# Moments of the expert gates on GpSimd instead of VectorE, in a decoder layer with written-out engine orders

## The chip, the cores and the metric

One core of one Trainium2 chip. The metric is the device time of one execution in microseconds, the median of the runs.

## The reference

A decoder layer on x of shape (16, 128, 128): 16 sequences of 128 tokens with 128 channels.

```python
x = x + rwkv_time_mixing(layernorm(x))        # projections key, value, receptance; a scan over tokens; wo
x = x + cross_attention(layernorm(x), ctx)    # 16 heads of 8, 77 context rows of 96
x = x + moe(layernorm(x))                     # 8 experts, 128 -> 512 -> 128, ReLU
```

The kernel's gates are the 1.5-entmax of the 8 router logits of a token, which the reference finds by 25 bisection steps. The kernel has it in closed form. With z = logits/2 less their largest, the support is the set of experts i with sum_j max(z_j - z_i, 0)^2 < 1. With its count k and the sums S1 of z and S2 of z^2 over it, the threshold is

```
mean   = S1/k
spread = (mean*S1 + 1 - S2)/k
tau    = mean - spread^0.5
gate_i = max(z_i - tau, 0)^2, divided by its sum over i
```

## The kernel before

The 16 sequences are worked in 8 chunks of 2 for the mixing part, and in 5 groups of 2, 2, 4, 4 and 4 for attention's steps and the experts. In a group each of the 32 slices of the hidden layer (8 experts by 4) goes through three engines. TensorE makes `hidden` (L1411 to L1413, three matmuls: low by high, high by low, high by high parts), ScalarE writes its ReLU twice (hid_hi L847, hid L851), GpSimd subtracts the two to get hid_lo (L639), and TensorE makes `down` from them (L1439 to L1441), which waits for hid_lo. hid has 2 buffers, hid_hi and hid_lo have 4, and bank_z has 2. After each expert's fourth slice, ScalarE copies the sum (yT, L871), TensorE turns it (`gated`, L1453) and VectorE multiplies it by the gate and adds it to the residual (L1227).

VectorE also works out the gates of each group in three steps: `router` (L1170 to L1175), `support` (L1184 to L1197) and `gates` (L1205 to L1211). GpSimd's own step `support` has one instruction, the power 0.5 (L682), since it is the engine that the kernel uses for powers; `gates` waits for it. Each instruction in such a chain is linked: it bumps a semaphore that the next one waits for. GpSimd also does the reciprocal roots of the layer norms (`stats`: a scalar add L649, a power L650), the low parts of the weights (`split`, L625), and two steps of the mixing (`exponent` L658, `denominator` L673 to L676).

The attention scores come in pairs: two matmuls (L1334) fill bank_s, VectorE takes the maximum (`peak`, L1125) and writes the gaps (`scores`, L1137), and only then may TensorE fill the banks with the next pair. Filler matmuls (`warm`, L1370) stand among TensorE's first steps. SyncE issues the DMAs.

Every engine runs its steps in an order written out by hand in PLACES: for each kind of step its places in the engine's queue. An engine works strictly through its list and waits where a semaphore is not there yet.

Of the kernel before, what the change touches and what calls it, by code (L numbers as in the profile page):

```python
# [113 lines left out]
def group_of(i):  # L114
# [7 lines left out]
        "load": (0, 4, 6, 10, 11, 13, 14, 15, 16, 18, 22, 29, 32, 33, 36, 37),  # L122
        "replicate": (1, 2, 3, 12, 20, 26, 27, 28, 35, 40, 41, 47, 57, 58, 59, 63),
        "keys": (5, 8, 17, 21, 30, 34, 43, 48, 50, 54, 56, 64, 67, 71, 72, 78),
        "stack": (7, 9, 19, 24, 31, 42, 44, 49, 51, 55, 60, 65, 68, 74, 75, 79),
        "query": (None, 23, 38, 45, 52, 61, 66, 76),
        "ask": (None, 25, 39, 46, 53, 62, 70, 77),
# [2 lines left out]
    "gpsimd": {  # L130
        "stats0": (0, 1, 3, 4, 7, 8, 17, 38),
        "exponent": (None, 2, None, None, None, 9, None, None, None, 14, None, None, None, 23, None, None, None, 31,
            None, None, None, 98, None, None, None, 119, None, None, None, 137, None, None),
        "denominator": (5, 13, 19, 28, 75, 113, 129, 147),
        "split": (6, 10, 12, 15, 16, 18, 20, 22, 24, 26, 37, 41, 44, 51, 60, 69),
        "stats1": (11, 21, 47, 72, 96, 125, 144, 157),
        "stats2": (25, 27, 55, 56, 81, 89, 103, 106, 124, 139, 149, 153, 179, 188, 189, 194),
        "hidden": (29, 30, 32, 33, 34, 35, 36, 39, 40, 42, 43, 45, 48, 49, 50, 52, 53, 54, 57, 58, 59, 61, 62, 63,
# [9 lines left out]
    "scalar": {
        "turn0": (0, 9, 11, 23, 27, 38, 82, 327),
        "key": (1, 14, 22, 37, 69, 240, 291, 344),  # L150
        "value": (2, 10, 16, 35, 79, 265, 311, 357),
        "receptance": (3, 21, 24, 34, 70, 271, 302, 352),
        "exp": (4, 5, 6, 7, 17, 18, 25, 28, 32, 33, 43, 44, 53, 64, 65, 72, 75, 85, 127, 161, 263, 264, 267, 272,
            329, 330, 337, 338, 354, 360, 388, 389),
        "keys": (8, 15, 19, 55, 76, 105, 131, 215, 227, 278, 282, 339, 358, 407, 415, 458),
        "split": (12, 13, 20, 30, 31, 41, 45, 51, 63, 66, 74, 98, 104, 128, 136, 154),
        "turn1": (26, 62, 135, 195, 245, 336, 386, 428),
        "query": (29, 67, 141, 198, 248, 340, 390, 431),
# [26 lines left out]
    "tensor": {
        "turn0": (0, 5, 10, 22, 23, 34, 86, 381),
        "key": (1, 11, 20, 33, 73, 272, 335, 397),
        "warm": (2, 8, 9, 15, 16, 19, 25, 28, 29, 39, 40, 41, 49, 53, 57, 61, 70, 76, 78, 79),
        "value": (3, 7, 12, 32, 83, 304, 358, 413),
# [1322 lines left out]
```

## Time and profile before

| | us |
|---|---|
| median of 3 runs | 357.94 |
| lowest and highest | 356.4, 358.67 |
| the profiled execution, its own time | 356.52 |
| its span, first to last instruction | 354.7 |
| TensorE busy, share | 330.4, 93% |
| VectorE busy, share | 261.5, 74% |
| ScalarE busy, share | 286.7, 81% |
| GpSimd busy, share | 249.4, 70% |

The profile is one execution, so its durations add up to 354.7 us and not to the median. A busy share says how much of the span an engine had an instruction running. A matmul's duration in it includes the way through the array, so neighbouring ones overlap and their starts are the better measure. In the rows below, PE is TensorE, DVE is VectorE, ACT is ScalarE and POOL is GpSimd; x4 at the end of a row says that four instructions in a row are merged, and brackets give the idle time ahead and what ended it.

### The profile page before, as it was taken

To read this page: it belongs to the slowest core of one execution; us is meant where nothing else is said; L and a number is where in the kernel's file an instruction comes from. 1 tells how busy PE (TensorE), PEld (TensorE's weight loads), DVE (VectorE), ACT (ScalarE), POOL (GpSimd) and SP (SyncE) were. 2 spreads that over 40 slices of the span, in tenths; PEclk is the share of its full clock that TensorE was granted. 3 is DMA by queue.
4 is the path that set the end of the run, shared out by engine and by line. 5 is a ranking of instruction groups with operands and counts; after the bars stand their busy time and mean duration, and the time that the engine had idled before them with its cause. 6 is when DMAs were issued, how large, how long until landed. Compare 5 with 4: busy or idle time off the path is not lost.

```text
span 354.7 us, 7103 instructions
## 1 busy us (share of the span) xinstructions
PE 330.4 (93%) x2058; PEld 287.7 (81%) x2058; DVE 261.5 (74%) x703; ACT 286.7 (81%) x653; POOL 249.4 (70%) x296
## 2 busy tenths in 40 slices
PE   2878898999869999999999999999999999999995
PEld 1656686898769999998888888888888887788785
DVE  6899999999787889789967877697435543947114
ACT  3345776998879999988988888788888886999993
POOL 2666858887884773668877758877566655899883
PEclk9999999999999999999999999999999999999999
DMA  6546258422621333153015004243021000000000
GB/s 193 122 133 161 89 135 200 110 74 63 143 50 39 96 78 101 49 94 60 3 44 120 0 2 114 66 117 107 0 54 41 0 2 0 31 2 0 1 2 30
DMA packets 32646, 24.15 MB, mean 68 GB/s; under 512 B 23136, under 2 KB 27584, under 8 KB 32608
## 3 DMA queue, kind: packets, MB, share of 16 engines
q1 hardware_dynamic: 32608, 23.70, 26.1%
q8 instruction: 17, 0.28, 0.3%
q14 instruction: 21, 0.17, 0.2%
HBM read 17.67 MB, written 6.01 MB: 67 GB/s over the span
## 4 chain that ended last, share of the span: by engine, by line
PE 75%; DVE 16%; issue 4%; POOL 2%; ACT 2%; DMA 1%; DVEq 0%; ACTq 0%; POOLq 0%
PE bank_z L1411 8%; PE bank_y L1439 8%; PE bank_z L1412 8%; PE bank_z L1413 8%; PE bank_y L1440 7%; PE bank_y L1441 7%; PE bank_o L1360 6%; PE bank_m L1343 4%; PE bank_m L1453 4%; PE bank_s L1334 2%; PE bank_o L1364 2%; PE bank_m L1271 2%; DVE gaps L1137 2%; DVE smax L1125 2%; PE bank_m L1272 2%
## 5 line engine op out<-in xcount | busy, mean ns | idle before, releaser
L639 POOL TENSOR_TENSOR hid_lo<-hid,hid_hi 128x512 fp32r<-128x512 f32 (+1 forms) x160 | 171.6, 1082 | 63.3 <-ACT hid L851 61.6
L847 ACT ACTIVATE hid_hi<-bank_z,pk 128x512 fp32r<-128x512 f32 (+1 forms) x160 | 96.9, 606 | 13.4 <-PE bank_z L1413 8.4
L851 ACT ACTIVATE hid<-bank_z,pk 128x512 f32<-128x512 f32 (+1 forms) x160 | 96.8, 605 | 0.7 <-POOL hid_lo L639 0.6
L1411 PE MATMUL bank_z<-x_hi,w_lo 128*128 128x512 f32 (+1 forms) x160 | 62.7, 392 | 0.3 <-ACT hid L851 0.2
L1439 PE MATMUL bank_y<-hid_hi,w_lo 128*128 128x512 f32 (+1 forms) x156 | 60.4, 387 | 0.5 <-POOL hid_lo L639 0.5
L1227 DVE SCALAR_TENSOR_TENSOR resid<-bank_m,gates,resid 128x128 f32<-128x128 f32 x126 | 36.0, 342 | 30.8 <-PE bank_m L1453 30.4
L1412 PE MATMUL bank_z<-x_lo,w_hi 128*128 128x512 f32 (+1 forms) x160 | 56.0, 350 | 0.0
L1413 PE MATMUL bank_z<-x_hi,w_hi 128*128 128x512 f32 (+1 forms) x160 | 56.0, 350 | 0.0
L1440 PE MATMUL bank_y<-hid_hi,w_hi 128*128 128x512 f32 (+1 forms) x156 | 54.4, 349 | 0.0
L1441 PE MATMUL bank_y<-hid_lo,w_hi 128*128 128x512 f32 (+1 forms) x156 | 54.3, 348 | 0.0
L1360 PEld LDWEIGHTS bank_o<-vbd,probT 128*128 128x128 f32 x256 | 33.8, 191 | 1.7 <-ACT probT L829 0.3
L1411 PEld LDWEIGHTS bank_z<-x_hi,w_lo 128*128 128x128 f32 x160 | 30.3, 189 | 4.5 <-ACT hid L851 1.3
L1413 PEld LDWEIGHTS bank_z<-x_hi,w_hi 128*128 128x128 f32 x160 | 30.1, 188 | 4.2
L1439 PEld LDWEIGHTS bank_y<-hid_hi,w_lo 128*128 128x128 f32 x156 | 29.5, 189 | 4.3 <-POOL hid_lo L639 1.4
L829 ACT ACTIVATE probT<-bank_m 128x256 f32<-128x256 f32 x64 | 27.3, 438 | 6.8 <-PE bank_m L1343 6.2
L1441 PEld LDWEIGHTS bank_y<-hid_lo,w_hi 128*128 128x128 f32 x156 | 29.3, 188 | 4.2
L1360 PE MATMUL bank_o<-vbd,probT 128*128 128x18 f32 x256 | 32.4, 249 | 0.0
L1412 PEld LDWEIGHTS bank_z<-x_lo,w_hi 128*128 128x128 f32 x160 | 30.4, 190 | 2.5
L1125 DVE TENSOR_REDUCE smax<-bank_s 128x8 f32<-128x616 f32 x32 | 25.3, 789 | 9.0 <-PE bank_s L1334 8.8
L1440 PEld LDWEIGHTS bank_y<-hid_hi,w_hi 128*128 128x128 f32 x156 | 29.7, 190 | 2.4
L820 ACT ACTIVATE prob<-gaps 128x512 f32<-128x512 f32 x64 | 28.0, 471 | 4.2 <-DVE gaps L1137 3.9
L625 POOL TENSOR_TENSOR w_lo<-w_raw,w_hi 128x512 fp32r<-128x512 f32 x16 | 20.9, 1307 | 8.8 <-ACT w_hi L713 8.8
(147 smaller groups left out, 673.2 us busy)
## 6 DMA issues: line engine op xcount, KB each, us to landing
k_stack<-k_spill SPq DMA_DIRECT2D x16, 308.0 KB, 3.8
w_raw<-w SPq DMA_DIRECT2D x16, 256.0 KB, 3.1
q_stack<-q_spill SPq DMA_DIRECT2D x7, 384.0 KB, 3.7
k_stack<-k_spill SPq DMA_DIRECT2D x16, 154.0 KB, 3.8
q_spill<-q_parts SPq DMA_DIRECT2D x7, 256.0 KB, 2.2
k_spill<-k_parts SPq DMA_DIRECT2D x64, 19.2 KB, 1.9
resid<-x SPq DMA_DIRECT2D x8, 128.0 KB, 3.0
k_spill<-hid SPq DMA_DIRECT2D x3, 308.0 KB, 2.4
```

What stands on the lines that cost most here:

```text
L639: nc.gpsimd.tensor_tensor(hid_lo[:, i % HIDS, 0:n], hid[:, i % HS, 0:n], hid_hi[:, i % HIDS, 0:n].bitcast(F32), ALU.subtract).then_inc(hid ...
L847: nc.scalar.activation(hid_hi[:, i % HIDS, 0:n], z, ACT.Relu, bias=bias)
L851: nc.scalar.activation(hid[:, i % HS, 0:n], z, ACT.Relu, bias=bias).then_inc(hid_ready, 1)
L1125: done(st, v.tensor_reduce(smax[:, u // 2 % 2, :].rearrange("p (q h) -> p q h", q=2), s, AX_X, ALU.max))
L1227: ins = v.scalar_tensor_tensor(r, src[:, b * C:(b + 1) * C], gates[:, g % 2, b, e:e + 1], r, ALU.mult, ALU.add)
L1360: ins = mm(outputs()[:, at], probT[:, n % 3, k * P:(k + 1) * P], vbd[:, i % 3, at], start=(q == 0 and k == 0), stop=False)
L1411: mm(z, w1_lo[:, at], hi, start=True, stop=False)
L1412: mm(z, w1_hi[:, at], lo, start=False, stop=False)
L1413: mm(z, w1_hi[:, at], hi, start=False, stop=True).then_inc(z_full, 1)
L1439: mm(y, w2_lo[:, at], hi, start=(s % FT == 0), stop=False)
L1440: mm(y, w2_hi[:, at], hi, start=False, stop=False)
L1441: ins = mm(y, w2_hi[:, at], lo, start=False, stop=(s % FT == FT - 1))
```

## The change

VectorE's `support` ends with the reciprocal of the count. GpSimd's `support` takes mean, spread, root and threshold, in seven linked instructions where it had one. The subtraction of the root moves there from `gates`. The fused add-and-subtract of the spread becomes two GpSimd instructions. So VectorE issues five instructions fewer per group and GpSimd six more, over five groups.

```diff
 (GpSimd, support)
                 pool.wait_ge(spread_ready, st[1] + 1)
-                nc.gpsimd.tensor_tensor(root[:, 0:n], spread[:, 0:n], half[:, 0:n], ALU.pow).then_inc(root_ready, 1)
+                s1, s2, iv = moments[:, 1, 0:n], moments[:, 2, 0:n], inv[:, 0:n]
+                mu, var = mean[:, 0:n], spread[:, 0:n]
+                link(nc.gpsimd.tensor_tensor(mu, s1, iv, ALU.mult))
+                link(nc.gpsimd.tensor_tensor(var, mu, s1, ALU.mult))
+                link(nc.gpsimd.tensor_scalar(var, var, 1.0, 1.0, ALU.add, ALU.mult))
+                link(nc.gpsimd.tensor_tensor(var, var, s2, ALU.subtract))
+                link(nc.gpsimd.tensor_tensor(var, var, iv, ALU.mult))
+                link(nc.gpsimd.tensor_tensor(root[:, 0:n], var, half[:, 0:n], ALU.pow))
+                nc.gpsimd.tensor_tensor(mu, mu, root[:, 0:n], ALU.subtract).then_inc(root_ready, 1)
 (VectorE, support)
                 link(v.tensor_reduce(moments[:, :, 0:n], inside[:, :, 0:n, :], AX_X, ALU.add))
-                link(v.reciprocal(iv, count))
-                link(v.tensor_tensor(mu, s1, iv, ALU.mult))
-                link(v.tensor_tensor(sp_, mu, s1, ALU.mult))
-                link(v.scalar_tensor_tensor(sp_, sp_, 1.0, s2, ALU.add, ALU.subtract))
-                v.tensor_tensor(sp_, sp_, iv, ALU.mult).then_inc(spread_ready, 1)
+                v.reciprocal(iv, count).then_inc(spread_ready, 1)
 (VectorE, gates)
                 dve.wait_ge(root_ready, g + 1)
-                link(v.tensor_tensor(tau, tau, root[:, 0:n], ALU.subtract))
                 link(v.tensor_tensor(xv, xv, wide(tau, n), ALU.subtract))
```

The order lists of all five queues are new. Of them, the lines that matter below:

```diff
 (GpSimd)
-        "support": (46, 71, 116, 163, 207),
+        "support": (40, 74, 115, 164, 207),
 (VectorE)
-        "support": (118, 158, 240, 342, 390),
-        "gates": (130, 174, 254, 349, 391),
+        "support": (118, 159, 241, 342, 390),
+        "gates": (130, 179, 248, 349, 391),
 (TensorE; the first places of each)
-        "key": (1, 11, 20, 33, ...      "value": (3, 7, 12, 32, ...
-        "receptance": (4, 18, 21, 27, ...      "warm": (2, 8, 9, 15, ...
+        "value": (1, 7, 13, 31, ...      "key": (2, 11, 18, 32, ...
+        "receptance": (3, 17, 20, 30, ...      "warm": (5, 8, 10, 12, ...
 (SyncE)
-        "store": (69, 73, 80, 81, 82),
+        "store": (56, 63, 80, 81, 82),
```

In place on GpSimd, `support` of group 0 comes after `stats` of chunk 7 and before slice 8 (before: after slice 11). That of group 1 comes after the last slice of group 0 (before: after slice 29). That of group 2 comes before group 2's first slice (before: after it). That of group 3 comes after slice 4 (before: after slice 3). That of group 4 stays after slice 10. VectorE's `attended` and `norm` of neighbouring sequences, ScalarE's copies and the filler matmuls shift among each other, most by a few places.

## Rows read from the trace of the kernel before

**Rows 1.** Busy times, first part of the page.

```profile
PE 330.4 (93%) x2058; PEld 287.7 (81%) x2058; DVE 261.5 (74%) x703; ACT 286.7 (81%) x653; POOL 249.4 (70%) x296
```

**Rows 2.** Busy us by stretch: PE, PEld, DVE, ACT, POOL; then clock, DMA share, GB/s.

```profile
20.00:40.00 20.00, 16.02 (x82) 12.21 (x81) 19.70 (x51) 11.16 (x30) 14.77 (x18) 1.00 0.52 134
100.00:120.00 20.00, 16.84 (x143) 16.43 (x142) 16.44 (x41) 16.77 (x46) 13.65 (x21) 1.00 0.16 46
320.00:340.00 20.00, 20.00 (x93) 15.95 (x92) 7.09 (x19) 18.71 (x32) 17.69 (x14) 1.00 0.00 0
```

**Rows 3.** Waits of TensorE, 100 to 130: total us, times, longest.

```profile
PE bank_s L1334 <- DVE gaps L1137: 3.2, 2, 3.0
```

**Rows 4.** Timeline of VectorE around group 1's moments: start us, us.

```profile
98.64 0.16 DVE L1194 TENSOR_TENSOR mean<-moments,inv 128x2 f32<-128x2 f32 x1
98.84 0.72 DVE L1195 TENSOR_TENSOR spread<-mean,moments 128x2 f32<-128x2 f32 x1
99.59 0.69 DVE L1196 SCALAR_TENSOR_TENSOR spread<-spread,moments 128x2 f32<-128x2 f32 x1
100.32 1.19 DVE L1197 TENSOR_TENSOR spread<-spread,inv 128x2 f32<-128x2 f32 x1
101.43 0.79 DVE L1125 TENSOR_REDUCE smax<-bank_s 128x8 f32<-128x616 f32 x1
```

**Rows 5.** Timeline of TensorE around its long stop.

```profile
98.27 0.45 PE L1334 MATMUL bank_s<-k_stack,q_stack 97*128 97x308 f32 x2
...
99.85 0.28 PE L1413 MATMUL bank_z<-x_hi,w_hi 128*128 128x256 f32 x1
103.11 0.56 PE L1334 MATMUL bank_s<-k_stack,q_stack 97*128 97x308 f32 x2 [2.98 <-DVE gaps L1137]
```

**Rows 6.** Timeline of VectorE, group 0: first of the four, and what follows.

```profile
70.86 0.16 DVE L1194 TENSOR_TENSOR mean<-moments,inv 128x2 f32<-128x2 f32 x1
...
71.53 0.79 DVE L1125 TENSOR_REDUCE smax<-bank_s 128x8 f32<-128x616 f32 x1
```

**Rows 7.** Timeline of GpSimd, 98 to 104.

```profile
98.81 1.47 POOL L639 TENSOR_TENSOR hid_lo<-hid,hid_hi 128x256 fp32r<-128x256 f32 x2 [0.67 <-ACT hid L851]
100.23 1.26 POOL L625 TENSOR_TENSOR w_lo<-w_raw,w_hi 128x512 fp32r<-128x512 f32 x1
...
102.92 0.19 POOL L649 TENSOR_SCALAR var_e<-mv 128x2 f32<-128x2 f32 x1
103.20 0.71 POOL L650 TENSOR_TENSOR rstd<-var_e,half_neg 128x2 f32<-128x2 f32 x1
```

**Rows 8.** Timelines of GpSimd and TensorE, group 1's first hid_lo and its use.

```profile
108.03 0.74 POOL L639 TENSOR_TENSOR hid_lo<-hid,hid_hi 128x256 fp32r<-128x256 f32 x1
...
112.75 0.37 PE L1439 MATMUL bank_y<-hid_hi,w_lo 128*128 128x256 f32 x1
```

**Rows 9.** The same, a hid_lo pair of group 0 and its use.

```profile
73.77 1.42 POOL L639 TENSOR_TENSOR hid_lo<-hid,hid_hi 128x256 fp32r<-128x256 f32 x2
...
76.31 0.28 PE L1439 MATMUL bank_y<-hid_hi,w_lo 128*128 128x256 f32 x1
```

**Rows 10.** Timeline of GpSimd at the start of group 2's hidden.

```profile
160.50 1.28 POOL L639 TENSOR_TENSOR hid_lo<-hid,hid_hi 128x512 fp32r<-128x512 f32 x1 [2.67 <-ACT hid L851]
```

**Rows 11.** Timelines of GpSimd and TensorE, group 3.

```profile
243.59 2.55 POOL L639 TENSOR_TENSOR hid_lo<-hid,hid_hi 128x512 fp32r<-128x512 f32 x2 [0.88 <-ACT hid L851]
...
246.75 0.48 PE L1439 MATMUL bank_y<-hid_hi,w_lo 128*128 128x512 f32 x1
```

**Rows 12.** The same, group 4, behind the root.

```profile
318.45 5.09 POOL L639 TENSOR_TENSOR hid_lo<-hid,hid_hi 128x512 fp32r<-128x512 f32 x4
...
321.06 0.48 PE L1439 MATMUL bank_y<-hid_hi,w_lo 128*128 128x512 f32 x1
```

**Rows 13.** The chain that ended last, at the start: start us, us.

```profile
9.36 0.85 PE bank_y L1370 x2
```

**Rows 14.** Timeline of GpSimd, 44 to 48.

```profile
45.49 0.45 POOL L649 TENSOR_SCALAR var_e<-mv 128x2 f32<-128x2 f32 x1
```

More of the change, by code:

```diff
@@ L121 @@
     "sync": {
[L122 to L127, printed above, removed]
-        "store": (69, 73, 80, 81, 82),
+        "load": (0, 3, 7, 11, 12, 14, 16, 19, 20, 21, 24, 27, 30, 32, 33, 38),
@@ L134 @@
[L134 to L138, printed above, removed]
[5 rows of a table removed]
+        "stats0": (0, 1, 2, 5, 7, 8, 11, 39),
+        "exponent": (None, 3, None, None, None, 9, None, None, None, 15, None, None, None, 18, None, None, None, 35,
+            None, None, None, 98, None, None, None, 119, None, None, None, 134, None, None),
@@ L144 @@
+        "denominator": (4, 14, 20, 28, 75, 109, 129, 147),
+        "split": (6, 10, 12, 16, 17, 19, 22, 23, 24, 25, 34, 44, 45, 50, 54, 69),
+        "stats1": (13, 21, 49, 71, 97, 125, 142, 156),
+        "stats2": (26, 27, 56, 59, 81, 88, 104, 107, 124, 140, 148, 154, 177, 185, 189, 194),
+        "hidden": (29, 30, 31, 32, 33, 36, 37, 38, 41, 42, 43, 46, 47, 48, 51, 52, 53, 55, 57, 58, 60, 61, 62, 63,
[5 rows of a table added]
             202, 203, 204, 205, 206, 208, 209, 210, 211, 212, 213, 214, 215, 216, 217, 218, 219, 220, 221, 222, 223,
@@ L155 @@
[L155 to L158, printed above, removed]
-        "scores": (36, 39, 46, 47, 50, 52, 56, 58, 91, 92, 96, 97, 106, 107, 113, 115, 166, 167, 173, 176, 179, 180,
-            184, 185, 228, 229, 238, 239, 244, 249, 250, 254, 283, 292, 293, 294, 303, 309, 317, 318, 359, 368, 369,
-            372, 377, 379, 391, 392, 418, 419, 438, 439, 447, 451, 459, 467, 475, 476, 481, 493, 495, 496, 499, 507),
@@ L168 @@
-        "hidden": (77, 78, 80, 81, 83, 84, 86, 93, 101, 102, 103, 112, 117, 120, 121, 129, 130, 133, 134, 142, 143,
[5 rows of a table removed]
+        "turn0": (0, 8, 11, 26, 27, 41, 83, 323),
+        "value": (1, 10, 15, 34, 80, 265, 312, 358),
+        "key": (2, 14, 22, 37, 68, 240, 291, 350),
+        "receptance": (3, 21, 25, 35, 70, 271, 302, 353),
+        "exp": (4, 5, 6, 7, 17, 19, 23, 24, 30, 33, 39, 43, 61, 62, 69, 72, 75, 102, 129, 134, 262, 263, 269, 277,
+            330, 331, 332, 334, 357, 361, 386, 387),
@@ new lines @@
+        "keys": (9, 16, 18, 54, 78, 112, 133, 215, 227, 278, 281, 333, 355, 407, 411, 460),
+        "split": (12, 13, 20, 31, 32, 40, 49, 51, 64, 65, 74, 100, 106, 123, 124, 162),
+        "turn1": (28, 63, 136, 196, 245, 339, 388, 426),
+        "query": (29, 66, 143, 198, 250, 342, 390, 433),
+        "scores": (36, 38, 45, 46, 50, 53, 55, 56, 86, 87, 95, 96, 103, 111, 114, 116, 170, 171, 175, 176, 180, 181,
+            184, 185, 228, 230, 238, 241, 243, 246, 249, 251, 290, 292, 293, 294, 307, 308, 315, 324, 359, 360, 369,
+            370, 377, 378, 391, 393, 418, 419, 430, 431, 443, 444, 457, 458, 469, 471, 482, 485, 494, 495, 501, 502),
@@ L185 @@
     "tensor": {
[L186 to L189, printed above, removed]
-        "receptance": (4, 18, 21, 27, 74, 311, 350, 405),
-        "context": (6, 13, 17, 56, 80, 113, 145, 242, 260, 319, 325, 390, 414, 474, 478, 538),
-        "mixed": (14, 42, 112, 164, 250, 373, 423, 477),
-        "turn1": (24, 65, 150, 218, 284, 387, 447, 495),
@@ new lines @@
+        "value": (1, 7, 13, 31, 84, 304, 363, 414),
+        "key": (2, 11, 18, 32, 72, 277, 334, 403),
+        "receptance": (3, 17, 20, 30, 73, 311, 355, 404),
+        "warm": (5, 8, 10, 12, 23, 24, 26, 27, 34, 36, 37, 46, 53, 57, 60, 70, 75, 76, 78, 79),
+        "context": (6, 14, 16, 55, 82, 117, 144, 242, 260, 318, 323, 386, 410, 474, 478, 535),
+        "mixed": (15, 41, 114, 169, 252, 375, 423, 477),
+        "turn1": (22, 63, 148, 220, 284, 388, 448, 492),
+        "query": (25, 68, 154, 224, 288, 394, 451, 507),
@@ new lines @@
+        "norm0": (1, 2, 8, 10, 15, 22, 25, 30, 42, 43, 49, 50, 95, 107, 165, 257),
+        "consts": (3,),
+        "maximum": (9, 31, 44, 66, 97, 208, 244, 283),
+        "exponent": (12, None, 13, 14, 33, None, 37, 39, 47, None, 48, 51, 74, None, 83, 86, 100, None, 128, 129,
+            213, None, 214, 215, 258, None, 262, 264, 284, None, 287, 305),
+        "weighted": (16, 40, 61, 87, 122, 220, 270, 294),
+        "scan_den": (18, 52, 65, 99, 131, 223, 272, 301),
+        "scan_num": (19, 53, 81, 104, 132, 226, 273, 313),
```

118 lines of the change are left out of this document (53 added, 65 removed), and 70 rows, old and new, of the table PLACES.

## The prediction

> **What bounds the kernel now.** I read, in this order, the page's busy times, a table of busy time by stretch, the waits of TensorE, and the timelines of three engines around one stop of TensorE. TensorE is busy 330.4 of 354.7 us [rows 1]. The stretches say where much of the rest lies: it is busy only 16.02 of 20 us at 20 to 40 and 16.84 at 100 to 120, but all 20.00 at 320 to 340, at full clock [rows 2]. So the kernel has two regimes. Up to about 120 us the other engines feed TensorE badly, VectorE above all (19.70 of 20 us busy at 20 to 40). Late in the kernel TensorE's own queue sets the pace. Two rules for costing follow. A microsecond by which TensorE starts its later queue earlier is a microsecond of the end. And what VectorE saves late is worth nothing, while a GpSimd that comes late there costs as soon as the slack between a hid_lo subtraction (L639) and the `down` matmul that uses it (L1439) is gone.
>
> One stop of TensorE stands out, 3.0 us long, and it waits for the gap subtraction of the scores (L1137) [rows 3]. The timeline of VectorE shows what it was doing: four instructions that this change takes away run from 98.64, 98.84, 99.59 and 100.32, and the score maximum starts only behind them, at 101.43 [rows 4]. TensorE had filled the two score banks at 98.27, ran out of other work after the matmul of 99.85, and took up again at 103.11, when the subtraction had read the banks [rows 5]. The four so stand in the path for 101.43 - 98.64 = 2.79 us, and the stop behind them is 2.98 us.
>
> **The change part by part.**
>
> VectorE, group 1. Without the four, the maximum can start once the reciprocal is done (98.64) and the banks are full, 98.27 + 0.45 = 98.72 [rows 5]. The subtraction then ends 101.43 - 98.72 = 2.7 us earlier, at 100.4, and TensorE, free at about 100.0, waits 0.3 to 0.5 us in place of 3.0. In the new order of VectorE the step `support` of group 1 is still directly ahead of `peak` and `scores` of that pair (places 158 and 159 become 159 and 160), with one `gated` more ahead of it, which stood a few places earlier before; I put 0.1 us on it. Gain: 2.5 us, with 1.0 (a new stop behind the subtraction) and 3.0 (the whole stop gone) as bounds.
>
> VectorE, other groups. In group 0 the four run undisturbed from 70.86 to 71.53, 0.67 us [rows 6]. They lie in the stretch in which VectorE feeds TensorE, but not in front of a stop of this size: 0.3 us, between 0 and 0.8. The subtraction of the root, which goes from `gates`, is one more step of the same kind and inside these bounds. Groups 2 to 4 lie where TensorE's queue is the bound: nothing.
>
> Why four steps cost 0.67 us in group 0 and 2.79 in group 1: in group 1 those of 98.84 and 99.59 end as GpSimd's two hid_lo subtractions end (from 98.81, 1.47 together), and that of 100.32 ends at 101.51, as GpSimd's weight split does (100.23, 1.26) [rows 4, 7]. Each sat out a GpSimd instruction. The Trainium skill ("SBUF — State Buffer", section "SBUF: two separate sides") has a rule for it: VectorE instructions with two SBUF inputs and GpSimd instructions contend for a port pair that is an exclusive lock, and the loser blocks for the whole instruction. The trace agrees, with 0.72, 0.69 and 1.19 us for steps that took 0.16 in group 0. By undisturbed durations alone the group 1 term would be 0.67 us; by the path in rows 4 and 5, and by the lock, it is the 2.5 I take.
>
> GpSimd, what is added. Per group one root becomes seven linked instructions: six more, five times. No row shows a multiply or subtraction on 2 or 4 elements. The nearest is the scalar add of `stats`: 0.19 us, with the next instruction 0.28 us behind its start (102.92 to 103.20). The power on two elements takes 0.71 us, but that is its own cost [rows 7]. I take 0.30 us each, near the scalar add: 1.8 us per group, 9 us in all. Bounds: 0.28 x 6 = 1.7 us and 0.71 x 6 = 4.3 us. [...]
>
> Who waits for that. GpSimd works its queue in order, so behind the seven stand hid_lo subtractions. Group 1: the new place is behind the last hid_lo of group 0, ahead of `denominator` and of group 1's first hid_lo, which ends at 108.77 and is used at 112.75 [rows 8]: 4.0 us of slack. Group 0: of the hid_lo pair at 73.77 the first is done at 74.48 and used at 76.31 [rows 9]: 1.8 us of slack, nothing lost at 1.8. Group 2: the new place falls into an idle stretch of 2.67 us [rows 10]: nothing. Group 3: the hid_lo pair of 243.59 starts after 0.88 us of idle, and its second is done at 246.14 and used at 246.75 [rows 11]; 1.8 - 0.88 - 0.61 leaves 0.3 us. Group 4: the first hid_lo behind the root is done at 318.45 + 5.09/4 = 319.72 and used at 321.06 [rows 12]; 1.8 - 1.34 leaves 0.5 us. TensorE is full in both places, so these 0.8 us are lost for good.
>
> Orders. 502 of TensorE's 697 places, 368 of ScalarE's 592, 279 of VectorE's 400, 84 of GpSimd's 229 and 67 of the DMA queue's 83 change, mostly by a few places; no other work is added or dropped. Late in the kernel that moves little, as TensorE has no gap to close. At the start one shift can be read off: the filler matmul at 9.36 (0.85 us, on the path) stood between `key` and `value` of chunk 0, ahead of the receptance that the first exponentials wait for [rows 13]. In the new order it comes behind the receptance; but `key`, which VectorE's maximum scan needs, now comes behind `value`. The one gains 0.85 us, the other takes part of it back: 0.4 us gained, bounds -0.5 and +1. For all else in the new orders before 120 us I put zero, 2 us either way. The stores of groups 0 and 1 come earlier in the DMA queue (69 to 56, 73 to 63); both wait for the last `gated` of their group, which stands on TensorE far ahead of the context matmul that the `keys` step before the store needs. Zero; were it late, the keys behind it would be.
>
> Sum: -2.5 - 0.3 - 0.4 + 0.3 + 0.5 = -2.4 us. The profiled execution took 356.52 us, 1.8 around its span, so one like it would take 354.1. The median of the three runs is 357.94, 1.4 above that execution, so I forecast 355.5 us, 0.7% below it. About 1% is what a measurement of this kernel can tell from no change.
>
> **The rivals.**
>
> A, GpSimd comes late (slower). The lock works both ways: the scalar add of 0.19 us takes 0.45 at 45.49 [rows 7, 14]. Six steps stretched by 0.26 us each make 3.3 us per group. With the slacks above, 1.34 in group 4, 1.5 in group 3 and 1.8 in group 0, that loses 3 x 3.3 - 4.7 = 5.2 us against gains of 3.2: 360.0 us. At 4.3 us per group it is 8.2 - 3.2, 362.9 us. It turns the sign from 2.6 us per group, where 7.8 - 4.7 equals the gain. Against it: held steps are the exception in the rows, and in the tail VectorE mostly idles.
>
> B, the stop moves (no change). Another stop of the same size takes its place, by the new order or because ScalarE, busy 16.77 of 20 us there [rows 2], is the next to be late. Then 357.9 us. Against it: from 100 to 130 TensorE waits for the scores' subtraction 3.2 us in two stops, 3.0 of it in this one [rows 3], so what follows has some room.
>
> C, the new orders close other gaps too (faster). TensorE idles 4.0 us at 20 to 40 [rows 2]; half of that on top gives 353.5 us.
>
> **How the numbers follow.** Forecast 0.50, A 0.12, B 0.22, C 0.16. The forecast's own range is 354 to 357.2, by the bounds of its main term and of the start. The 8-in-10 range goes on to C with its 2 us for the orders' unknown, to B and to the near end of A: 352.5 to 360. Faster by over 1% is below 354.4: C and a quarter of the forecast, 0.28. Slower by over 1% is above 361.5: the upper part of A and an order that goes wrong at the start, 0.10. Within 1%: 0.62.
>
> **What would show it.** Right: VectorE goes from group 1's reciprocal into the score maximum within 0.3 us (or the `gated` between); TensorE's longest stop between 90 and 120 us is under 1 us and its busy time at 100 to 120 above 19; each group shows six GpSimd steps of 0.2 to 0.3 us; no stop on hid_lo over 1 us in groups 3 and 4. Wrong: small steps of 0.5 us or more (A); a stop of 2 us or more anywhere between 60 and 125 us (B); a first hid_hi of group 0 that comes over 1 us earlier or later (the start mis-sized).

## The result and the profile after

The changed kernel took 360.02 us (median of 13 runs, 359.7 to 364.44), the kernel before 358.13 us in the same comparison (13 runs, 355.97 to 359.85). The ratio is 1.0091, with a 95% interval of 1.007 to 1.0112: slower by 0.9%, where 0.7% faster was forecast, and 0.02 us above the upper end of the range. The two medians alone lie only 0.5% apart, 1.9 us; but in all later comparisons the kernel before took 356.5 to 356.7 us, and 360.02 is 1.0% above that. The execution of the changed kernel that was profiled took 362.84 us, span 361.0; most others took 359.9 to 360.1. So its trace holds some 2.8 us that the typical run does not have, and I come back to that.

The first part of the page, beside [rows 1]:

```profile
PE 335.5 (93%) x2058; PEld 290.4 (80%) x2058; DVE 259.8 (72%) x678; ACT 286.9 (79%) x653; POOL 256.2 (71%) x326
```

VectorE has 25 instructions fewer, GpSimd 30 more, as the change says. TensorE has the same 2058 matmuls and is busy 5.1 us longer with them. Busy time by stretch (PE, PEld, DVE, ACT, POOL, then the granted clock, DMA share, GB/s), beside [rows 2], with two finer stretches from the start:

```profile
20.00:40.00 20.00, 16.23 (x68) 12.49 (x66) 17.46 (x44) 8.34 (x22) 13.85 (x18) 0.83 0.58 138
100.00:120.00 20.00, 19.03 (x160) 18.59 (x159) 17.86 (x45) 18.79 (x50) 15.91 (x27) 1.00 0.14 30
320.00:340.00 20.00, 19.72 (x89) 14.81 (x88) 7.58 (x16) 17.56 (x30) 18.13 (x21) 1.00 0.00 0
...
24.00:28.00 4.00, 3.08 (x13) 2.74 (x14) 3.36 (x12) 1.12 (x4) 3.03 (x4) 0.65 0.83 208
28.00:32.00 4.00, 3.86 (x11) 2.76 (x10) 2.30 (x11) 1.72 (x5) 2.62 (x4) 0.50 0.79 207
```

Two things are to be seen. At 100 to 120 TensorE works 19.03 us instead of 16.84: the stop is gone. At 20 to 40 it looks as busy as before (16.23 against 16.02) but shows 68 matmuls instead of 82, at a granted clock of 0.83, and VectorE, 19.70 us busy before, is busy 17.46: something has made VectorE wait.

**Group 1, where the gain was expected.** VectorE (beside [rows 4]) goes from the reciprocal (L1200) straight into the maximum (L1133), and TensorE's stop (beside [rows 3, 5]) is 0.87 us instead of 2.98:

```profile
105.14 0.17 DVE L1200 RECIPROCAL inv<-moments 128x2 f32<-128x2 f32 x1
105.23 0.78 DVE L1133 TENSOR_REDUCE smax<-bank_s 128x8 f32<-128x616 f32 x1
106.04 0.80 DVE L1145 TENSOR_TENSOR gaps<-bank_s,smax 128x616 f32<-128x616 f32 x1
```

```profile
104.51 0.45 PE L1336 MATMUL bank_s<-k_stack,q_stack 97*128 97x308 f32 x2
106.89 0.55 PE L1336 MATMUL bank_s<-k_stack,q_stack 97*128 97x308 f32 x2 [0.87 <-DVE gaps L1145]
```

**GpSimd's seven steps,** here those of group 0 (L684 to L690), with the hid_lo subtractions behind them:

```profile
77.38 0.19 POOL L684 TENSOR_TENSOR mean<-moments,inv 128x2 f32<-128x2 f32 x1 [0.74 <-DVE inv L1200]
77.66 0.20 POOL L685 TENSOR_TENSOR spread<-mean,moments 128x2 f32<-128x2 f32 x1
...
78.76 0.70 POOL L689 TENSOR_TENSOR root<-spread,half 128x2 f32<-128x2 f32 x1
79.54 0.20 POOL L690 TENSOR_TENSOR mean<-mean,root 128x2 f32<-128x2 f32 x1
79.69 2.37 POOL L639 TENSOR_TENSOR hid_lo<-hid,hid_hi 128x256 fp32r<-128x256 f32 x3
```

Each small step takes 0.19 to 0.20 us and the next starts 0.28 us behind it: six cost 1.7 us. It is the same in all five groups of this execution, and nothing holds them.

**The start, where the loss is.** VectorE before group 0's mixed product:

```profile
19.96 1.40 DVE L969 TENSOR_SCALAR xn_mix<-resid,mv,rstd 128x128 f32<-128x128 f32 x1 [0.60 <-POOL rstd L650]
21.28 1.77 DVE L1071 RECIPROCAL tc<-tb 128x64 f32<-128x64 f32 x4
22.97 0.24 DVE L969 TENSOR_SCALAR xn_mix<-resid,mv,rstd 128x128 f32<-128x128 f32 x1
...
31.21 0.60 DVE L969 TENSOR_SCALAR xn_mix<-resid,mv,rstd 128x128 f32<-128x128 f32 x2 [1.66 <-PE bank_m L1262]
```

TensorE at the same time:

```profile
24.19 0.71 PE L1283 MATMUL bank_m<-pk,ta 128*128 128x128 f32 x4 [1.94 <-DVE ta L1079]
25.63 0.68 PE L1311 MATMUL bank_m<-ctx,w 96*128 96x77 f32 x2 [0.73 <-DVE vbd L1121]
...
27.05 1.06 PE L1273 MATMUL bank_m<-xT,w_now 128*128 128x256 f32 x2
27.90 1.06 PE L1274 MATMUL bank_m<-xT,w_before 128*128 128x256 f32 x2
...
42.15 1.12 PE L1273 MATMUL bank_m<-xT,w_now 128*128 128x256 f32 x2 [2.12 <-ACT er L775]
```

In its order of before, TensorE stood 0.72 us for this product. Now it stands 1.94 and 0.73 us. Behind that, pairs of matmuls start 0.85 us apart (27.05, 27.90), where the same pairs are 0.43 apart at full clock: the granted clock is 0.50 at 28 to 32, which is the 1.2 GHz level of the two. The third stop, 2.12 us on ScalarE's receptance copy (`er`), was 1.54 before.

**A ledger.** To place the difference I read at what time the first matmul of certain hidden slices starts, written as group.slice; such a slice is a mark. I took only slices ahead of which TensorE has the very same set of steps in the old and the new order, so that a step moved across the mark is not taken for a gain. Each entry is the distance to the profiled execution of before, in us.

| kernel | 0.3 | 0.20 | 0.22 | 0.31 | 1.7 | 2.4 | 2.9 | 3.4 | 4.10 | 4.17 | 4.31 |
|---|---|---|---|---|---|---|---|---|---|---|---|
| before, start | 61.46 | 87.61 | 91.47 | 103.86 | 117.80 | 164.25 | 176.29 | 236.27 | 313.97 | 324.65 | 345.77 |
| changed | +6.82 | +6.53 | +5.37 | +3.42 | +3.37 | +4.48 | +4.51 | +5.43 | +5.29 | +6.27 | +6.30 |
| instructions only | -0.37 | +2.17 | +1.97 | -0.71 | +0.28 | +0.33 | +1.74 | +1.69 | +1.74 | +2.71 | +2.71 |
| orders only | +4.04 | +5.40 | +4.11 | +4.42 | +5.51 | +6.61 | +6.64 | +7.57 | +8.70 | +9.14 | +9.13 |
| changed, old start | -0.68 | +0.34 | -0.80 | -2.76 | -2.81 | -1.62 | -1.60 | -0.68 | -0.85 | +0.15 | +0.17 |
| group 1 alone | -0.43 | -0.44 | -0.46 | -3.14 | -2.11 | -2.11 | -2.11 | -2.18 | -2.16 | -2.16 | -2.13 |
| group 0 alone | -0.43 | +2.13 | +2.03 | +2.59 | +4.28 | +4.34 | +4.34 | +4.29 | +4.28 | +4.27 | +4.27 |
| groups 2, 3, 4 | -0.65 | -0.66 | -0.69 | -0.69 | +0.45 | +0.47 | +1.88 | +1.83 | +1.93 | +2.90 | +2.94 |
| old start, old end | -0.26 | +0.42 | -0.62 | -2.58 | -2.63 | -0.97 | -0.97 | -0.97 | -0.95 | -0.94 | -0.92 |

The row of the changed kernel tells the story: 6.8 us are lost before the first mark, 3.1 us come back between 0.20 and 0.31, and 2.9 us go again behind 1.7. The end, +6.30, is what its own time says (362.84 against 356.52). Each row is one execution. Seven of the kernels have the same start (all rows but "changed" and "orders only"), and at 0.3 they differ by up to 0.7 us, the execution of before being the latest. "Changed" and "orders only" also do the same work up to 0.3, and there they differ by 2.8 us (+6.82 and +4.04), and the clock fell less in the second:

```profile
24.00:28.00 4.00, 3.11 (x15) 2.54 (x16) 3.93 (x15) 1.48 (x4) 3.31 (x5) 0.83 0.78 206
28.00:32.00 4.00, 3.21 (x10) 1.90 (x9) 3.66 (x10) 1.99 (x6) 3.00 (x4) 0.75 0.82 223
```

These 2.8 us are just what the profiled execution of the changed kernel lies above its median. So I use the steps within a row, and the first column only where it is large.

### The profile page after: what moved, and what is told of

Read it like the earlier page. It is cut to its first block, busy times and chain, and to the rows that moved or that the text cites. A ratio compares the mean times of both kernels' runs of the same rounds, so it can differ in the third digit from the quotient of the medians.

```text
span 361.0 us, 7108 instructions
## 1 busy us (share of the span) xinstructions
PE 335.5 (93%) x2058; PEld 290.4 (80%) x2058; DVE 259.8 (72%) x678; ACT 286.9 (79%) x653; POOL 256.2 (71%) x326
## 4 chain that ended last, share of the span: by engine, by line
PE 74%; DVE 12%; POOL 5%; issue 3%; ACT 3%; DMA 2%; SPq 0%; DVEq 0%; ACTq 0%; POOLq 0%
PE bank_z L1413 8%; PE bank_z L1414 7%; PE bank_z L1415 7%; PE bank_y L1441 7%; PE bank_y L1442 7%; PE bank_y L1443 7%; PE bank_o L1362 6%; PE bank_m L1345 4%; PE bank_m L1455 3%; PE bank_s L1336 3%; PE bank_m L1273 2%; PE bank_m L1274 2%; PE bank_o L1366 2%; PE bank_m L1313 2%; POOL hid_lo L639 2%
## 5 line engine op out<-in xcount | busy, mean ns | idle before, releaser
L1441 PE MATMUL bank_y<-hid_hi,w_lo 128*128 128x512 f32 (+1 forms) x156 | 59.6, 382 | 0.7 <-ACT yT L879 0.7
L1133 DVE TENSOR_REDUCE smax<-bank_s 128x8 f32<-128x616 f32 x32 | 25.4, 794 | 10.9 <-PE bank_s L1336 10.5
L879 ACT ACTIVATE yT<-bank_y,pk 128x512 f32<-128x512 f32 (+1 forms) x39 | 23.5, 602 | 4.0 <-PE bank_y L1443 3.1
```

The lines of the kernel that those rows point to most:

```text
L1441: mm(y, w2_lo[:, at], hi, start=(s % FT == 0), stop=False)
```

## The experiments

All comparisons are with the kernel before on the same chip, which took 356.5 to 356.7 us there (medians of 9 to 21 runs). "The start" is what stands in each queue ahead of the first hidden slice (102 steps on VectorE, 81 on TensorE).

**The two halves of the change.** The changed instructions with the orders of before:

```diff
 PLACES: as in the kernel before
 (GpSimd and VectorE, support and gates: as in the change)
```

> The moved instructions with all five order lists as they were before. Theory 1 (the loss sits in the new orders before 60 us, the move itself gains what it takes out of the path of group 1): about 2 us faster than before, ratio 0.993 to 0.997, TensorE's stop at 100 us gone, first hidden slice at 59 us as before. Theory 2 (GpSimd's longer chain costs, or the stop moves elsewhere): same as before or slower, ratio 1.000 to 1.010, with lateness that grows behind the places of the chain, in groups 0, 3 and 4.

It took 358.92 us (356.64 to 360.0), ratio 1.0058 [1.0036, 1.0081]. The instructions of before with the new orders:

```diff
 PLACES: as in the changed kernel
 (GpSimd and VectorE, support and gates: as before)
```

> The instructions as before, all five order lists new. Theory 1: slower than the change itself, ratio 1.010 to 1.017, with the first hidden slice about 4 to 6 us late, and the group 1 stop of TensorE back. Theory 2: about as before, ratio 0.998 to 1.003.

It took 366.35 us, ratio 1.0286 [1.0254, 1.0317]. So each half is slower alone. The orders by themselves cost 9.7 us; with the moved instructions in them 6 to 7 of these are taken back, some of it by group 1's stop, which is 3.50 us long here.

**Filler matmuls.** Four more of them behind the mixed product of chunk 0:

```diff
-WARM = 20
+WARM = 24
```

> The change with four more filler matmuls on TensorE behind the mixed step of chunk 0, where its clock fell from 2.4 to 1.2 GHz at 25 us in the profiled execution after a stop of 1.94 us. Theory 1a (the loss at the start is mostly the fallen clock): the clock stays at 1.00 in the stretch 24 to 48 us and the kernel gains 2 to 4 us on the change, ratio to before 0.995 to 1.003. Theory 1b (the loss is waits between engines that the new order makes, the clock only follows): no gain or a loss of up to 1.7 us from the fillers themselves, ratio 1.008 to 1.014.

360.88 us, ratio 1.0128 [1.0096, 1.016]: no gain, as Theory 1b had it. But the clock fell all the same (granted clock 0.57 at 24 to 28; first mark +5.62), so the run does not show what a full clock would have given back, nor does it test the new places of the fillers.

**The start as before.** The changed kernel, with the steps ahead of the first hidden slice in the order of before on all queues. Two of the lines on TensorE:

```diff
-        "value": (1, 7, 13, 31, 84, 304, 363, 414),
-        "key": (2, 11, 18, 32, 72, 277, 334, 403),
+        "key": (1, 11, 20, 33, 73, 277, 334, 403),
...
+        "value": (3, 7, 12, 32, 84, 304, 363, 414),
```

> The change, but each engine works the steps that come before the first hidden slice in the order of before; the rest in the new order. Theory 1: the first hidden slice is back at 59 to 60 us, and the kernel is as fast as the move alone, ratio 0.990 to 0.998. Theory 2, or the new orders behind the start being worse too: ratio 1.000 to 1.010.

356.19 us (12 runs), ratio 0.9994 [0.9986, 1.0003]. The start is worth 360.02 - 356.19 = 3.8 us in the median, or 3.5 by the two ratios. At the first mark of the profiled executions it is 7.5 us against the changed kernel and 4.7 against "orders only", which differ by the clock. The whole loss against before lies there. What is left of the change, -0.4 us, cannot be told from no change: its gain in group 1 is given back in other stretches (+1.0 us from 0.3 to 0.20, +1.2 from 1.7 to 2.4, +0.9 from 2.9 to 3.4, +1.0 from 4.10 to 4.17).

**The move, group by group,** with the orders of before. A tuple says in which groups GpSimd does the steps:

```diff
+MOVED = (1,)
...
-                v.reciprocal(iv, count).then_inc(spread_ready, 1)
+                if st[1] in MOVED:
+                    v.reciprocal(iv, count).then_inc(spread_ready, 1)
+                    return
```

> The kernel before, all its orders kept, with mean, spread, root and threshold on GpSimd in group 1 alone; the other four groups keep VectorE's steps. Theory 1 (the move pays only where VectorE runs late, and costs in groups 0, 2 and 4): the 2.7 us that the moved instructions alone gained between hidden slice 0.24 and 1.0 stays, and the 2.3 us of group 0, 1.4 of group 2 and 0.9 of group 4 go, so 353.5 to 355 us beside 356.6, a ratio of 0.991 to 0.996, with every hidden slice up to 0.24 within 0.3 us of before. Theory 2 (the losses of the moved instructions in other groups are what group 1's gain pays back, because later work only comes to wait for something else): the gain of group 1 is gone by the end of group 2, ratio 0.998 to 1.003.

354.12 us (353.88 to 354.39), ratio 0.9925 [0.9898, 0.9951]: the fastest kernel of the study. From 0.22 to 0.31 it gains 2.7 us; TensorE's stop is 0.30 us, and it is busy 19.76 of 20 us at 100 to 120:

```profile
97.98 0.17 DVE L1214 RECIPROCAL inv<-moments 128x2 f32<-128x2 f32 x1
98.28 0.80 DVE L1146 TENSOR_REDUCE smax<-bank_s 128x8 f32<-128x616 f32 x1
```

```profile
99.97 0.55 PE L1359 MATMUL bank_s<-k_stack,q_stack 97*128 97x308 f32 x2 [0.30 <-DVE gaps L1158]
```

1.0 us of it goes again between 0.31 and 1.7, in pauses of a few tenths at 104 to 110, behind GpSimd's chain of 101.70 to 104.08. What makes those pauses I did not settle. The rest stays to the end.

> The kernel before, all its orders kept, with the steps on GpSimd in group 0 alone. Theory 1 (VectorE's gate step now waits 2 us for GpSimd's chain, with attended, norm and weigh queued behind it, and ScalarE's first hidden tile waits for hid_lo): hidden slice 0.24 starts 1.5 to 2.5 us later than before and most of that stays, 358 to 359.3 us, ratio 1.004 to 1.008. Theory 2 (what was lost in group 0 with all groups moved was a fallen clock by chance of that one profiled execution): slice 0.24 within 0.5 us of before, ratio 0.999 to 1.002.

360.75 us (358.12 to 361.06), ratio 1.0092 [1.006, 1.0125]. Theory 1 holds in kind, and the price, 4.1 us in the median, is twice what was expected: 2.6 us from 0.3 to 0.20, and 1.7 more from 0.31 to 1.7. The second part lies in group 1, where nothing is moved. There TensorE stops for 2.98 us as in the kernel before, but the granted clock behind it is 0.55 at 104 to 108 and 0.60 at 108 to 112, where the execution of before had 1.00. VectorE's `gates` (L1231) is the first to be late, and what stands in its queue behind it, the normalisation, the weighting and the attended rows, comes late with it. On TensorE two stops follow, and then a stretch at half clock:

```profile
77.15 0.41 DVE L1075 SCALAR_TENSOR_TENSOR tb<-er,tc 128x256 f32<-128x256 f32 x1
79.54 0.17 DVE L1231 TENSOR_TENSOR xs<-xs,mean 128x16 f32<-128x16 f32 x1 [1.98 <-POOL mean L703]
```

```profile
81.92 0.36 PE L1436 MATMUL bank_z<-x_hi,w_lo 128*128 128x256 f32 x1 [0.71 <-ACT hid L872]
83.47 0.46 PE L1408 MATMUL bank_m<-pk,headsT 128*128 128x128 f32 x2 [0.96 <-DVE resid L1252]
```

```profile
84.00:88.00 4.00, 4.00 (x23) 4.00 (x22) 3.44 (x9) 1.93 (x6) 1.89 (x3) 0.59 0.21 66
```

ScalarE's hid (L872) is late since it writes into a buffer that GpSimd's hid_lo, queued behind the chain, has not read yet.

> The kernel before, all its orders kept, with the steps on GpSimd in groups 2, 3 and 4 alone. Theory 1 (each group's price is its own: 1.4 us of group 2, 0 of group 3, 0.9 of group 4, as read where all groups were moved): slices up to 1.24 as in before, 2.24 later by 1.2 to 1.6 us, the last by 2 to 2.6 us; 358 to 359.2 us beside 356.6, ratio 1.004 to 1.0075. Theory 2 (the moved group 0 or 1 had brought these in): under 0.8 us in all, ratio 0.999 to 1.003.

359.17 us (357.47 to 359.47), ratio 1.0064 [1.0048, 1.008]. Theory 1 holds: 2.4 to 2.9 costs 1.4 us, group 3 nothing, 4.10 to 4.17 costs 1.0. The 1.1 us between 0.31 and 1.7, where nothing is moved, are a matter of the clock: this execution had the same stop as before (2.97 us), but a granted clock of 0.58 at 104 to 108 behind it, where the one of before had 1.00. Group 2's price comes by a way of its own. VectorE works `gates` at nearly the same time as before (its step `xs` starts at 167.77, before at 167.66). But GpSimd, late by its longer chain, now does four hid_lo subtractions without a gap, where it had idle gaps of 0.49 and 0.17 us between the last three before. Three steps of VectorE in a row are held by them instead of one, with TensorE's one stop at the end:

```profile
168.62 5.19 POOL L648 TENSOR_TENSOR hid_lo<-hid,hid_hi 128x512 fp32r<-128x512 f32 x4
169.18 0.78 DVE L1235 TENSOR_TENSOR excess<-excess,inv 128x32 f32<-128x32 f32 x1
169.99 1.22 DVE L1236 SCALAR_TENSOR_TENSOR gates<-excess 128x32 f32<-128x32 f32 x1
171.14 1.54 DVE L1092 TENSOR_TENSOR ta<-ta,tc 128x256 f32<-128x256 f32 x1
```

```profile
173.73 0.68 PE L1306 MATMUL bank_m<-pk,ta 128*128 128x128 f32 x4 [1.10 <-DVE resid L1179]
```

The same `ta` in the kernel before ran in the gap on GpSimd (idle from 169.99 to 170.48):

```profile
169.96 0.41 DVE L1071 TENSOR_TENSOR ta<-ta,tc 128x256 f32<-128x256 f32 x1
```

This is what the Trainium skill ("SBUF — State Buffer", section "SBUF: two separate sides") says of a VectorE instruction with two SBUF inputs that meets a GpSimd instruction: the one that comes second is blocked for the whole of the other. The trace agrees, 1.54 against 0.41 us.

**The start, queue by queue.** The changed kernel with the old start, and one queue's start as changed. TensorE's and then VectorE's:

```diff
 (TensorE)
-        "warm": (2, 8, 9, 15, 16, 19, 25, 28, 29, 39, 40, 41, 49, 53, 57, 61, 70, 76, 78, 79),
+        "warm": (5, 8, 10, 12, 23, 24, 26, 27, 34, 36, 37, 46, 53, 57, 60, 70, 75, 76, 78, 79),
...
```

> The change with all start orders as before (356.19 us on this measure) but TensorE's, which is the changed kernel's: key and value products swapped, warm-up products placed anew. Theory 1 (TensorE's own start order is what costs; its fillers stand earlier, so fewer lie in the pause ahead of the mixed product): most of the 3.8 us between the two kernels comes back, 359 to 360.2 us, first hidden slice 4 us or more later. Theory 2 (the cost is VectorE's or ScalarE's order): 355.5 to 357 us, first hidden slice within 1 us.

> The change with all start orders as before but VectorE's, which is the changed kernel's: among others the third and fourth stats step ahead of the exponents, exponent of chunk 1 later, norm steps earlier. Theory 1 (TensorE's order costs): 355.5 to 357 us. Theory 2 (VectorE's order costs: the exponent of chunk 1 comes 2.8 us later than before, and mixed is normalised 1.2 us later): 358.5 to 360.2 us, first hidden slice 3 us or more later than before.

361.28 us, ratio 1.0133 [1.0104, 1.0162], and 361.54 us, 1.0133 [1.0105, 1.0161]. Neither theory: each queue by itself costs 5 us (first mark +6.73 and +6.09), more than the 3.8 us of all queues together. The starts of ScalarE, GpSimd and the DMA queue were not run alone. The exchange of `key` and `value` of chunk 0 alone, on TensorE and on ScalarE:

```diff
 (TensorE)
-        "key": (1, 11, 20, 33, 73, 277, 334, 403),
+        "key": (3, 11, 20, 33, 73, 277, 334, 403),
...
-        "value": (3, 7, 12, 32, 84, 304, 363, 414),
+        "value": (1, 7, 12, 32, 84, 304, 363, 414),
```

> The change with the start orders of before (356.19 us), and in them one pair exchanged: value.0 ahead of key.0, on TensorE's order and on ScalarE's. Theory 1 (VectorE is over 97 per cent busy from 20 to 48 us, so whatever comes late at its first key-dependent step, the running maximum of chunk 0, is not made up): the maximum starts 1.5 us later and the first hidden slice 1 to 2 us later, 357.2 to 358.3 us. Theory 2 (the swap is free, as the prediction had it, since VectorE has other steps until then): first hidden slice within 0.5 us, 355.8 to 356.7 us.

358.12 us (357.97 to 358.63), ratio 1.0043 [1.0031, 1.0055], 1.9 us more than with the old start (1.7 by the ratios). VectorE now waits for the keys, at the very start:

```profile
12.24 0.70 DVE L1001 TENSOR_TENSOR_SCAN mx<-decay_row,k_sb 128x258 f32<-128x258 f32 x1 [2.30 <-ACT k_sb L767]
```

With the old start this scan ran at 9.88. VectorE had other steps that it could have done first, but its order (unchanged here) puts the scan ahead of them. TensorE stops for 1.39 and 1.45 us (up to 14.5 and 17.1 us), and then the granted clock is 0.51 at 16 to 20 and 0.64 at 20 to 24, where it was 1.00 with the old start; how much of the 1.9 us is wait and how much clock was not separated. TensorE's new start costs 3 us more than this exchange (which also turns the pair round on ScalarE). The rest of that start, with the new places of the fillers, was not run alone.

VectorE's start in two halves, its first 31 steps and the rest:

```diff
 (VectorE, first 31 steps)
-        "stats0": (0, 3, 4, 8, 9, 16, 18, 41),
-        "norm0": (1, 2, 6, 10, 19, 22, 25, 26, 45, 46, 49, 50, 97, 107, 165, 257),
+        "stats0": (0, 4, 5, 6, 7, 11, 17, 41),
+        "norm0": (1, 2, 8, 10, 15, 22, 25, 30, 45, 46, 49, 50, 97, 107, 165, 257),
```

> The change with the start orders of before (356.19 us), but VectorE's first 31 steps in the changed kernel's order: statistics of chunks 3, 4 and 5 and a normalisation of chunk 2 ahead of the exponents of chunk 0. Theory 1 (VectorE's loss comes from work of later chunks taken ahead here): 358.5 to 360.5 us, first hidden slice 3 us or more later. Theory 2 (it comes from the steps behind): 355.8 to 357 us, first hidden slice within 1 us.

> The other half: the change with the start orders of before (356.19 us), but VectorE's steps from the 32nd on in the changed kernel's order, where the normalisation of chunk 4 comes ahead of that of group 0's mixed rows, and steps of chunks 2 and 3 ahead of score steps of group 0. Theory 1 (the loss comes from the first 31 steps): 355.8 to 357 us. Theory 2 (it comes from here, since the normalisation of the mixed rows is on group 0's path to the query product): 358.5 to 360.5 us, first hidden slice 3 us or more later.

355.92 us, ratio 0.9983 [0.9974, 0.9992], and 361.61 us, 1.0136 [1.0123, 1.0149]. The first half costs nothing; the second costs 5.4 us (5.1 by the ratios), all that VectorE's start costs. Two edits out of it were run alone, the exchange of two normalisations and two steps of later chunks taken early; its other shifts were not. In the first of these runs the maximum of chunk 2 stands behind all four normalisations, and not between the pairs as in the changed kernel:

```diff
 (VectorE, the exchange)
-        "norm0": (1, 2, 6, 10, 19, 22, 25, 26, 45, 46, 49, 50, 97, 107, 165, 257),
+        "norm0": (1, 2, 6, 10, 19, 22, 25, 26, 42, 43, 49, 50, 97, 107, 165, 257),
...
-        "norm1": (42, 43, 79, 80, 136, 137, 172, 173, 206, 207, 267, 268, 306, 307, 338, 340),
+        "norm1": (44, 45, 79, 80, 136, 137, 172, 173, 206, 207, 267, 268, 306, 307, 338, 340),
```

> The change with the start orders of before (356.19 us), and in VectorE's order one exchange: the two normalisations of chunk 4 go ahead of the two of group 0's mixed rows, with the maximum of chunk 2 between them, as in the changed kernel. Theory 1 (chunk 4's rows are normalised into the tile from which TensorE still has to transpose chunk 3, so VectorE stands still for 1.0 us and the query product comes 1 to 1.5 us later, in a stretch without slack): 357.3 to 359.5 us. Theory 2 (what costs are the exponents and maxima taken ahead of score steps): 355.9 to 356.8 us.

```diff
 (VectorE, two steps early)
-        "maximum": (7, 31, 44, 73, 99, 208, 244, 283),
-        "exponent": (11, None, 12, 13, 33, None, 34, 38, 47, None, 48, 64, 75, None, 81, 84, 101, None, 128,
+        "maximum": (7, 31, 44, 65, 99, 208, 244, 283),
+        "exponent": (11, None, 12, 13, 33, None, 34, 38, 47, None, 48, 51, 75, None, 81, 84, 101, None, 128,
```

> The change with the start orders of before (356.19 us), and in VectorE's order two steps of later chunks taken early as in the changed kernel: the last exponent step of chunk 2 thirteen places earlier, the running maximum of chunk 3 seven places earlier. Theory 1 (the normalisation exchange costs the most): 356 to 357.2 us. Theory 2 (these two steps start ScalarE's exponentials of chunk 2 earlier, ahead of which the receptance of chunk 2 then has to wait, and TensorE waits for its bank): 358 to 360.5 us, with TensorE's wait for ScalarE's receptance near 36 us grown from 1.5 us to over 2.3.

359.03 us, ratio 1.0054 [1.0035, 1.0073], so 2.8 us (2.1 by the ratios); and 357.49 us, 1.0023 [1.0006, 1.004], so 1.3 us (1.0), a little over what Theory 1 gave it. The exchange is the larger part, and over 1 us of the 5.4 stays unplaced. The normalised rows of chunk 4 go into a tile from which TensorE has yet to turn chunk 3's. With the pair of the mixed rows behind them, VectorE stands still, in a stretch where it was busy all the time:

```profile
27.61 0.25 DVE L959 BATCH_NORM_AGGREGATE mv<-bn 128x2 f32<-128x6 f32 x2
29.29 1.12 DVE L977 TENSOR_SCALAR xn_mix<-resid,mv,rstd 128x128 f32<-128x128 f32 x4 [1.43 <-PE bank_m L1270]
```

From there the loss grows, and the chain can be followed in the run with the whole second half. The receptance copy of ScalarE waits for VectorE's `tb`, as it writes into the tile that `tb` reads. ScalarE with the old start, and then in that run:

```profile
36.09 0.38 ACT L783 ACTIVATE er<-bank_m 128x256 f32<-128x256 f32 x1 [1.33 <-DVE tb L1070]
```

```profile
39.16 0.38 ACT L783 ACTIVATE er<-bank_m 128x256 f32<-128x256 f32 x1 [2.56 <-DVE tb L1070]
```

and TensorE gets its bank back only then: its stop there is 1.54 us in the one and 2.63 us in the other. The copy is 3.1 us late. Then the granted clock falls; 40 to 44 us with the old start, and in that run:

```profile
40.00:44.00 4.00, 4.00 (x34) 3.67 (x32) 3.86 (x10) 2.79 (x8) 3.92 (x5) 1.00 0.22 68
40.00:44.00 4.00, 4.00 (x17) 3.30 (x17) 3.96 (x10) 2.36 (x7) 0.00 (x0) 0.60 0.21 61
```

TensorE gets through half as many matmuls there. So a stop of 1 us on VectorE goes together with 3 us on ScalarE's copy and 5.4 us in the end, part of it by the clock. It is not the exchange alone that makes the long stop on the copy: the run with two steps taken early has it too (2.62 us, the wait that its Theory 2 named), and costs only 1.3 us.

Last, the opposite edit: the changed kernel, with only this stretch of VectorE's order put back.

```diff
 (VectorE, in the changed kernel)
-        "norm0": (1, 2, 8, 10, 15, 22, 25, 30, 42, 43, 49, 50, 95, 107, 165, 257),
+        "norm0": (1, 2, 8, 10, 15, 22, 25, 30, 45, 46, 49, 50, 97, 107, 165, 257),
```

> The changed kernel with all its orders but one stretch: VectorE's steps 32 to 102 go back into the order of before. The other engines and VectorE's first 31 steps stay changed. Theory 1 (this stretch of VectorE's order is what costs at the start, whatever the other engines do): 356.5 to 358.3 us beside the 360.0 of the changed kernel. Theory 2 (the start orders are a matched set, so that any mixture costs as much as the worst part): 359.5 to 362 us.

368.86 us (367.25 to 371.44), ratio 1.0346 [1.0307, 1.0385]: 8.8 us slower than the changed kernel (9.1 by the ratios). Theory 1 falls. The stretch that costs 5.4 us beside the old orders of the others saves 8.8 beside their new ones. Theory 2 holds in kind, and was far too mild in size. TensorE waits 4.5 us in one stop for a probability tile of ScalarE (L836), and VectorE 3.7 us for `k_parts`. The orders of the queues are a matched set; a price of one part of a start order holds only beside the others as they were. So it is shown that the start orders as a whole cost the time, but not which entries of them do so in the changed kernel.

**Behind group 1.** The old start, the changed order from there to about slice 1.8, and from there on the order and instructions of before (so the steps are moved in groups 0 and 1):

```diff
+MOVED = (0, 1)
...
 (VectorE)
-        "support": (118, 159, 241, 342, 390),
+        "support": (118, 159, 240, 342, 390),
```

> The steps on GpSimd in groups 0 and 1 alone; orders: start as before, the changed kernel's from the first hidden slice to about slice 1.8, and from there on as before, with groups 2 to 4 on VectorE. Theory 1 (behind slice 1.8 the new orders and the moved steps of groups 2 to 4 lose 3.3 us, and both lie behind the cut): slice 1.8 about 3 us earlier than before as with the old start alone (-3.2), and the distance kept to the end: 353 to 354.3 us beside 356.6, ratio 0.990 to 0.9945. Theory 2 (the lead at slice 1.8 is only work put off, which has to be done later in any order): the lead is gone by group 3, 355.5 to 357.5 us.

355.5 us (355.47 to 355.6), ratio 0.9964 [0.995, 0.9977]. Between the theories: the lead of 2.6 us at 1.7 is 1.0 at 2.4, lost between the orders' changeover and 127 us, and then it is kept to the end (-0.97, -0.92), where the changed kernel with the old start goes on losing, 0.9 us at 3.4 and 1.0 at 4.17. So those two losses do belong to what stands there in the changed kernel; how much of the 1.2 to 1.7 us between 1.7 and 2.4 is put-off work stays open.

**The candidate.** Group 1 alone on GpSimd, with VectorE's first 31 steps in the changed order:

```diff
-        "stats0": (0, 3, 4, 8, 9, 16, 18, 41),
+        "stats0": (0, 4, 5, 6, 7, 11, 17, 41),
```

> The candidate from what was found: the kernel before with the steps on GpSimd in group 1 alone, all orders as before but VectorE's first 31 steps in the changed order. If the 0.3 us by which those 31 steps beat the old start is real and adds to group 1's 2.5 us: 353.5 to 354 us, ratio 0.990 to 0.993. If it is chance or belongs to the other order: within 0.3 us of group 1 alone, 353.8 to 354.8 us, ratio 0.992 to 0.995.

354.6 us (354.47 to 354.79), ratio 0.9939 [0.9926, 0.9951]. No gain over group 1 alone (354.12); the 0.3 us were a matter of the other orders or of chance. The version to keep is the kernel before with the steps moved in group 1 only, 0.75% faster than before.

## Why the prediction was wrong

**The step that failed: the orders at the start.** The prediction had "0.4 us gained, bounds -0.5 and +1" for the key/value exchange and, "for all else in the new orders before 120 us I put zero, 2 us either way". The start costs 3.8 us in the median (3.5 by the ratios). The exchange alone, forecast as a gain, costs 1.9 us beside the old orders; the zero for all else had no row behind it, and VectorE's steps behind its first 31 alone cost 5.4 us beside the old orders of the others. The warning stood in [rows 2]: VectorE was busy 19.70 of 20 us at 20 to 40, so a step that makes it stand finds little idle time to be made up in, and its order there was changed. I read off TensorE's list and not VectorE's, though I had just written that VectorE sets the pace. Which entries of the lists cost the time in the changed kernel stays open, since the opposite edit made it slower. The sign that the prediction named for it, a first hid_hi of group 0 over 1 us off, is there. With 3.8 in the place of -0.4 and nothing else changed, the sum -2.4 becomes +1.8 us. That this is close to 360.02 - 358.13 = 1.9 is luck: by the ratio of 1.0091 the difference is 3.3 us. The other terms of the sum, -2.0 us together, came to -0.4 us (356.19 against 356.61 with the start as before), so the start was the largest error and not the only one.

**Group 1's stop: right.** 2.5 us forecast, bounds 1.0 and 3.0. In the changed kernel 1.95 us between 0.22 and 0.31, with a stop of 0.87 left; moved by itself 2.7, of which 1.0 goes again before 1.7. The reciprocal leads into the maximum within 0.1 us, TensorE is above 19 at 100 to 120, and no stop of 2 us stands between 60 and 125: rival B is out. (At 0.20 to 0.22 the new orders give another 1.2 us, also in the kernel with new orders only, which I had not foreseen.)

**GpSimd's steps: right.** 0.30 us each were forecast, 0.28 measured, in all groups of the changed kernel; rival A's held steps did not come there. (With group 0 alone moved, two of its steps took 0.24 and 0.46 us, and the six 2.0 us.) The row of the scalar add was the right row.

**Who waits for them: half right.** In the changed kernel groups 0 and 2 cost nothing, as said (-0.3 and 0.0 us across them), but with the new places. With the orders of before they cost 2.6 and 1.4 us, as my slack was only that of the hid_lo queue. VectorE's `gates` waits for the same chain (1.98 us in group 0), with other work queued behind it, and I had named that wait in describing the kernel and then not priced it. With the old start the stretch of group 0 costs 1.0 us in the new orders too, but that is not the chain: it is 1.4 us with the new orders and the old instructions. Group 3's 0.3 us did not come. Group 4's 0.5 were 1.0 us (4.10 to 4.17) with the orders of before: behind a late hid_lo (a stop of 0.16 us with groups 2, 3 and 4 moved) ScalarE's next hid is late too, and a stop of 0.28 us on it follows. In the changed kernel the same stretch costs 1.0 us, but the new orders alone cost 0.4 there, so the move's share is nearer the 0.5 of the forecast. "Late in the kernel that moves little, as TensorE has no gap to close" holds for gains, not for losses: the new orders lose 1.1 us from 1.7 to 2.4 and 0.9 at the end of group 2, where TensorE stands 0.69 us on a residual addition of VectorE.

**Rival C,** orders that close gaps, was the wrong sign for the start. The slower side had 0.10 above 361.5 us, and its one mechanism was GpSimd's, at 0.12. An order that goes wrong at the start was named as one of its cases, without a price.

## What to carry to other kernels

An order list is part of the change: where an engine is busy 98% of a stretch, read its list for that stretch entry by entry, and ask of each step that now comes earlier what it must wait for, since all behind it waits too. A chain handed to another engine has two sets of waiters, the receiver's queue and the giver's next step that needs the result; price both. And move such a chain only where a stop shows that the giver is late: with the orders of before, one group of five was worth 2.6 us here, group 0 cost 4.1 and the other three together 2.5.
